# Projecting the queries once and spreading their rows by transfers in a cross-attention, recurrence and expert kernel

## The chip, the cores and the metric

The kernel runs on all 8 cores of one Trainium2 chip. Core 2b+h works on sequence b of the batch and on half h of its 256 tokens. There is one launch, and the cores exchange nothing. The metric is the device time of the slowest core in microseconds (us); the runs before the change gave 285.14, 285.56 and 286.85 us, a median of 285.56.

## The reference

Three blocks with residuals follow each other. In short:

```
x = x + cross_attention(layernorm(x), ctx)      # 16 heads of 16, 256 queries, 4096 keys of width 256
x = x + gated_recurrence(layernorm(x))          # scan over the 256 tokens
x = x + experts(layernorm(x))                   # 8 experts, top 2, and a shared one
cross_attention: q = xn@Wq+bq; k,v = ctx@Wkv+bkv; softmax(q k^T / 4 with mask) v @ Wout + bout
```

Everything is in float32. The change touches the cross-attention alone.

## The kernel before, in words

**Front.** The context comes in 8 chunks of 512 tokens (`load_chunk`, L311, two buffers). ScalarE rounds a chunk to its high part (`split_high`, L929), and VectorE (chunks 0 to 3) or GpSimd (4 to 7) computes the low part (`split_low`, L1111 and L436). TensorE projects keys and values in three passes each, high by high and the two mixed ones (`project_keys` L566, `project_values` L577). Keys go to `kp`, as a high part by ScalarE (`key_high`, L935) and a low part by VectorE (`key_low`, L1116).

**Keys and queries by heads.** For the scores, each pair of heads needs its rows at partitions 0 and 64: 3 helper rows (ones, mask, maxima) and 3 times 16 rows with the parts of the head, high, high and low for keys, high, low and high for queries. For the keys SyncE sends them from `kp` into one of six half slots `kslot`, six transfers at a time (`key_rows`, L316; `piece` L324 for the first two pairs, as soon as their chunks are there; `fill` L329 for the others). For the queries TensorE itself makes the spread layout `qall`: the weights are copied three times into a wide, zeroed tile `wqx` (L449 by GpSimd), and each of the 8 pairs is projected by itself (`project_queries`, L590). ScalarE rounds the result (L946), GpSimd masks it (L440), and VectorE subtracts (L1122).

**Maxima.** The softmax needs the maximum of each row first. A unit is one or two blocks of 512 keys: TensorE fills one or two PSUM banks (`unit`, L606) and VectorE reduces them (`read_unit`, L1127). Units alternate between two places in PSUM, so that one may be filled only when the unit two before is read. The order of the first units is that of `FIRST_PIECES` (L58); 28 units of two blocks are woven into the front: after the keys of chunk c, half i and the values of chunk c-2 come `WOVEN[c, i]` units, and `TRAIL` (L62) says how many come behind the last values. Each of these stretches, for c = 3 to 7 and i = 0, 1, is called step (c, i) here. When the last unit of a pair is read, its maxima are split by GpSimd, turned by TensorE (`turn_max`, L634) and copied into `qall` by ScalarE.

**Loop.** `LOOP` (L67) is an order written out by hand, one string for each pair: S are the scores of 256 keys (L644), whose exponential ScalarE takes (L1004), P the product with the values (`weigh`, L661), W and s units of two blocks and of one, T the turning of a pair's sum, X `turn_max`. In the last string D stands for five drained pieces of work: three weight matrices are centred (`centre`, L674), the output of the first 14 heads is turned (`turn_on`), and multiplied by the output weights (`wout`). In all there are 128 S and 128 P; 200 blocks are left for the loop, as 69 W and 62 s. Scores have two places in PSUM, so S waits for the exponential two steps back.

**Behind the loop** come the last pair's output, the recurrence and the experts, which the change leaves alone.

The order of the transfers is SyncE's program (L345 to L406): each waits in line behind the one before it, and behind what that one waits for.

Of the kernel before, what the change touches and what calls it, by code (L numbers as in the profile page):

```python
# [16 lines left out]
P = 128  # L17
B, T, D = 4, 256, 256
S = 4096
# [16 lines left out]
K_PARTS = (0, 0, 1)  # L36
SLOTS = 6
# [25 lines left out]
PRE_UNITS = sum(WOVEN.values()) + sum(TRAIL.values())  # L63

# [3 lines left out]
    "sSWSsPWSSsPWSPSsWSPPSsWSPPsSWSPsSWPPSsWSPPsSWSPsX",  # L68
    "WPSsSWPPsSWSsPSWSsPPWSsPPWSSsPPWSTSPWSsPPSWSsPPWSSsPWX",
    "sPSWSsPPWSsSPWSsPSWPTSSWPPsSWPPsSWSPPSWsSPPWSsPSWSPsX",  # L70
    "WPsSSWPPsSWSPPsSWSPPTSWSPPSWsSPPSWSsPPWSSsPWSsPSWX",
    "sPPWSSsPPWSsSPWSsPSWSsPPWSsPPWSSTPWSsPPWSSsPPWSsPSWSPsX",
    "WPsSSWPPsSWSsPSWSsPPWSsPPWSSTPWSsPPSWSsPPWSSsPPWSsSPWX",
    "sPSWSsPPWSSsPPWSsSPPWSsSPPWSsSPPWsSPSWSsPSWSPPSX",
    "PTSSDPPPSSDPPSSTDPPSSPPSSDPPSSDPPSSPPSSPPPP",
)
DRAINED = ("centre0", "centre1", "centre2", "turn_on", "wout")


def make_units():  # L80
# [7 lines left out]
    at, count = left[0], {k: 0 for k in "SPTXD"}  # L88
    for what in "".join(LOOP):
        if what in "Ws":  # L90
            n = 2 if what == "W" and at + 1 < PAIRS * BLOCKS else 1
            order.append(("U", len(units)))
            units.append((at, n))
            at += n
            continue
        if what == "T":
            order.append(("U", len(units)))
# [4 lines left out]
    assert at == PAIRS * BLOCKS and count == {"S": STEPS, "P": STEPS, "T": PAIRS - 1, "X": PAIRS - 1, "D": len(DRAINED)}  # L102
# [8 lines left out]

DRAIN_TURNS = [n for n in range(LAST_BLOCKS + 1, len(UNITS))]

# [3 lines left out]
def build(nc, x, ctxT_in, mask, carry_in, Wq, Wk, Wv, Wout, wlast_in, cols_in, rows_all, AqT, AkT, AvT, AoT, gateT, guT, downT, out):  # L117
    with ExitStack() as top:
# [11 lines left out]

        x_sb = sb("x_sb", [P, NQ, D])
# [8 lines left out]
        cols = sb("cols", [P, NC + PAIRS + 4])  # L140
        bk_col, bq_col, low_col = cols[:, 0:NC], cols[:, NC:NC + PAIRS], cols[:, NC + PAIRS:NC + PAIRS + 1]
        half_rows, not_first = cols[:, NC + PAIRS + 1:NC + PAIRS + 3], cols[:, NC + PAIRS + 3:NC + PAIRS + 4]
        zerob = sb("zerob", [P, P], BF16)
        scratch = ExitStack()
        q_high = [sb(f"q_high{i}", [P, T], F32R, scope=scratch) for i in range(2)]
# [12 lines left out]
        q_cut = [sb(f"q_cut{i}", [P, T], scope=scratch) for i in range(2)]  # L158
# [3 lines left out]
        sb("behind_q_cut", [P, P])  # L162
# [50 lines left out]
        scratch = ExitStack()  # L213
        wqx = sb("wqx", [P, NC, PAIRS * P], scope=scratch)
        scratch.close()
# [67 lines left out]
        LATE = (8 + HPB) * 16  # L283

# [23 lines left out]

        @block.sync
        def _(sp):  # L310
            def load_chunk(c):  # L311
# [63 lines left out]
            for half in range(2):  # L375
                sp.wait_ge(sem("v_proj"), 2 * (NCH - 2 + 2 * half))
                copy_aux(half, 4 + half)
                fill(2, half)
            sp.dma_start(wout_sb[:, :, :], Wout).then_inc(sem("wout_loaded"), 16)
# [29 lines left out]
        def _(pool):  # L409
# [18 lines left out]

            def inverse_root(name, n):
# [10 lines left out]
            def query_cut(pair):  # L440
                pool.wait_ge(sem("q_high"), pair + 1)
                if pair >= 2:
                    pool.wait_ge(sem("q_done"), pair - 1)
                pool.tensor_scalar(q_cut[pair % 2][:, :], q_high[pair % 2][:, :].bitcast(F32), low_col, 1.0, ALU.mult,
                                   ALU.mult).then_inc(sem("q_cut"), 1)

            pool.wait_ge(sem("wq_loaded"), 16)
            pool.wait_ge(sem("wqx_zero"), 1)
            for r in range(len(K_PARTS)):  # L449
                pool.tensor_copy(wqx[:, :, :].rearrange("p c (h e) -> p c h e", e=ROW)[:, :, :, AUX + HD * r:AUX + HD * (r + 1)],  # L450
                                 wq_sb[:, :, :].rearrange("p c (h e) -> p c h e", e=HD)).then_inc(sem("wqx_ready"), 1)
# [4 lines left out]
            pool.wait_ge(sem("cols_loaded"), 16)  # L456
# [23 lines left out]
            def constants():  # L480
                made = sem("made")
                for m, v in ((spread, 0.0), (starts, 0.0), (block_mask, 1.0)):
# [11 lines left out]
                                   pattern=[[HD, HP], [0, HD]], channel_multiplier=-1).then_inc(sem("consts"), 1)  # L494

                pool.wait_ge(sem("bc_loaded"), 32)
# [49 lines left out]
        def _(pe):  # L546
# [43 lines left out]
            def project_queries(pair):  # L590

                if pair >= 2:
                    pe.wait_ge(sem("q_done"), pair - 1)
                for c in range(NC):
                    m = pe.matmul(ps[:, 6 + pair % 2, 0:T], wqx[:, c, pair * P:(pair + 1) * P], sxnT[:, c, :],  # L595
                                  start=c == 0, stop=c == NC - 1)
# [9 lines left out]
            def unit(n):  # L606
# [4 lines left out]
                else:  # L611
                    pe.wait_ge(sem("q_done"), PAIRS)
# [3 lines left out]
                for g in range(g0, g0 + blocks):  # L616
                    pair, b = divmod(g, BLOCKS)
                    if g in PIECE_START:
# [67 lines left out]
            def drain(what):  # L686
                if what == "turn_on":
                    pe.wait_ge(sem("on_ready"), 1)
                    turn_tiles("drained", 4, on)
                elif what == "wout":  # L690
                    pe.wait_ge(sem("onT_ready"), 1)
                    pe.wait_ge(sem("wout_loaded"), 16)
                    for t in range(NQ):
                        for c in range(NC):
                            m = pe.matmul(ps[:, 4, t * D:(t + 1) * D], onT[:, c, t * P:(t + 1) * P], wout_sb[:, c, :],
                                          start=c == 0, stop=c == NC - 1)
                    m.then_inc(sem("drained"), 1)
                else:
                    centre(int(what[-1]))
# [10 lines left out]
            pe.wait_ge(sem("wqx_ready"), len(K_PARTS))  # L710
# [701 lines left out]
```

## Time and profile before

| what | before |
| --- | --- |
| median of 3 runs | 285.56 us |
| profiled execution, its own time | 284.0 us |
| its span, slowest core | 282.3 us (cores 281.1 to 282.3) |
| granted TensorE clock | 1.00 on all cores |
| busy: PE, DVE, ACT, POOL | 96%, 76%, 65%, 15% |
| chain that ended last | PE 81%, DVE 10%, DMA 3%, ACT 3% |

PE is TensorE's matmuls, PEld its weight loads, DVE VectorE, ACT ScalarE, POOL GpSimd, SP SyncE with its queue SPq. The time of an execution is a little above its span, since something lies around it: 1.7 us here. Matmuls are pipelined, so that a group of them has a duration longer than the distance to the next. The span falls into the start (to 18.9 us), the front with the projections (to 80.9 us), the loop (to 240.5 us) and the rest.

### The profile page before, as it was taken

What the parts mean: (1) busy time and instruction counts of PE and PEld (TensorE: products, weight loads), DVE (VectorE), ACT (ScalarE), POOL (GpSimd) and SP (SyncE); (2) the same over time, 40 slices, a digit from 0 to 9 for tenths busy, and PEclk for the clock granted to TensorE, in tenths of its full rate; (3) what the DMA queues carried; (4) which work ended last, traced back from release to release, by engine and by line L of the source; (5) the groups of instructions that cost most, each with busy time, mean ns of one, the idle gap of its engine ahead of it and who ended that gap; (6) DMA issues with size and microseconds to landing.
All of it is one profiled execution on the core that took longest, in us unless ns stands there. A gap on an engine that the chain in (4) does not pass through costs nothing.

```text
span 282.3 us, 5964 instructions; the slowest of 8 cores (281.1 to 282.3 us)
## 1 busy us (share of the span) xinstructions
PE 270.0 (96%) x2430; PEld 168.5 (60%) x2430; DVE 214.3 (76%) x308; ACT 183.6 (65%) x243; POOL 42.5 (15%) x72
## 2 busy tenths in 40 slices
PE   6889999988999999999999999999999999998996
PEld 2468888766765555555565555555564655675554
DVE  3595588887999999899988999998986250577451
ACT  2465644422269887887889887888888777463141
POOL 7443437300005000002000000000000000106000
DMA  5645334220369852369986515500000000000000
GB/s 143 223 126 159 111 130 136 70 78 30 101 118 204 210 111 70 74 137 281 235 183 131 102 23 103 111 2 0 2 2 0 3 2 0 2 0 0 2 1 19
DMA packets 9883, 24.26 MB, mean 86 GB/s; under 512 B 3016, under 2 KB 5640, under 8 KB 8424
## 3 DMA queue, kind: packets, MB, share of 16 engines
q1 hardware_dynamic: 9568, 23.62, 34.1%
q8 instruction: 19, 0.31, 0.5%
q10 hardware_dynamic: 288, 0.27, 0.5%
q14 instruction: 8, 0.07, 0.1%
HBM read 10.93 MB, written 0.13 MB: 39 GB/s over the span
## 4 chain that ended last, share of the span: by engine, by line
PE 81%; DVE 10%; DMA 3%; ACT 3%; issue 2%; POOL 1%; SPq 0%; ACTq 0%; DVEq 0%
PE ps L670 21%; PE ps L603 17%; PE ps L656 12%; PE ps L573 8%; DVE pm L1139 7%; PE ps L586 7%; PE ps L548 3%; PE ps L884 3%; DMA ctx_raw<-in_ctxT 3%; PE ps L595 3%; PE ps L902 1%; ACT pT L1004 1%; PE ps L683 1%; PE ps L564 1%; PE ps L842 1%
## 5 line engine op out<-in xcount | busy, mean ns | idle before, releaser
L1139 DVE TENSOR_REDUCE pm<-ps 128x2 f32<-128x1024 f32 (+1 forms) x159 | 154.4, 1011 | 13.5 <-PE ps L603 11.9
L1004 ACT ACTIVATE pT<-ps 128x1024 f32<-128x1024 f32 x128 | 124.5, 1023 | 26.9 <-PE ps L656 23.8
L603 PE MATMUL ps<-kslot,qall 51*128 51x512 f32 x256 | 69.8, 456 | 2.9 <-DVE pm L1139 2.3
L670 PE MATMUL ps<-pT,vall 128*17 128x256 f32 x1024 | 70.5, 383 | 0.1
L656 PE MATMUL ps<-qall,kslot 51*128 51x256 f32 x512 | 57.4, 297 | 0.9 <-ACT pT L1004 0.7
L656 PEld LDWEIGHTS ps<-qall,kslot 51*128 51x128 f32 x512 | 44.5, 185 | 17.0 <-ACT pT L1004 7.5
L603 PEld LDWEIGHTS ps<-kslot,qall 51*128 51x128 f32 x256 | 29.3, 184 | 28.8 <-DVE pm L1139 19.4
L670 PEld LDWEIGHTS ps<-pT,vall 128*17 128x17 f32 x1024 | 22.0, 96 | 26.5 <-issue 7.7
L476 POOL CAST mt<-nm 128x4 fp32r<-128x4 f32 x8 | 1.5, 190 | 150.2 <-DVE nm L1145 150.2
L937 ACT ACTIVATE kp<-ps,cols 128x512 fp32r<-128x512 f32 x16 | 11.0, 689 | 18.3 <-PE ps L573 18.3
L924 ACT ACTIVATE vall<-ps 128x512 f32<-128x512 f32 x16 | 9.9, 621 | 16.0 <-PE ps L586 16.0
L564 PE MATMUL ps<-identb 128*128 128x512 bf16 x58 | 17.0, 441 | 2.4 <-POOL identb L417 2.4
L586 PE MATMUL ps<-wv_high,ctx_high 128*128 128x256 f32 x64 | 18.8, 294 | 0.0
L586 PE MATMUL ps<-wv_high,ctx_low 128*128 128x256 f32 x64 | 18.1, 283 | 0.0
L586 PE MATMUL ps<-wv_low,ctx_high 128*128 128x256 f32 x64 | 18.0, 282 | 0.0
L573 PE MATMUL ps<-ctx_high,wk_high 128*128 128x512 f32 x32 | 13.9, 434 | 0.7 <-DVE ctx_low L1113 0.7
L1119 DVE SCALAR_TENSOR_TENSOR kp<-ps,cols,kp 128x512 fp32r<-128x512 f32 x16 | 11.8, 744 | 2.8 <-ACT kp L937 2.8
L586 PEld LDWEIGHTS ps<-wv_high,ctx_high 128*128 128x128 f32 x64 | 12.2, 190 | 1.5 <-issue 1.1
L573 PE MATMUL ps<-ctx_high,wk_low 128*128 128x512 f32 x32 | 12.5, 391 | 0.0
L573 PE MATMUL ps<-ctx_low,wk_high 128*128 128x512 f32 x32 | 12.5, 391 | 0.0
L586 PEld LDWEIGHTS ps<-wv_high,ctx_low 128*128 128x128 f32 x64 | 12.2, 190 | 0.4
L564 PEld LDWEIGHTS ps<-identb 128*128 128x128 bf16 x58 | 6.3, 111 | 10.2 <-issue 4.3
(202 smaller groups left out, 256.8 us busy)
## 6 DMA issues: line engine op xcount, KB each, us to landing
kslot<-kp SPq DMA_DIRECT2D x72, 128.0 KB, 4.0
ctx_raw<-in_ctxT SPq DMA_DIRECT2D x8, 512.0 KB, 4.2
kslot<-kp SPq DMA_DIRECT2D x42, 64.0 KB, 2.4
gu<-in_guT SPq DMA_DIRECT2D x1, 2304.0 KB, 13.8
wd<-in_downT SPq DMA_DIRECT2D x1, 1152.0 KB, 14.4
kslot<-kp SPq DMA_DIRECT2D x12, 32.0 KB, 1.9
bc<-in_rows SPq DMA_DIRECT2D x1, 288.0 KB, 3.9
wlast<-in_wlast SPq DMA_DIRECT2D x1, 258.0 KB, 6.4
```

The costliest lines, as they stand in the source:

```text
L548: return pe.matmul(dst, src, idt, start=True, stop=True, is_transpose=True, **k)
L564: pe.matmul(ps[:, bank, :], identb[:, :], identb[:, :].unsqueeze(1).broadcast_to([P, 4, P]), start=True, stop=True)
L573: m = pe.matmul(ps[:, key_bank(c) + g, :], wk[wi][:, dc, g * P:(g + 1) * P], part[:, dc, :], start=n == 0, stop=n == len(SPLIT_PASSES) - 1)
L586: m = pe.matmul(ps[:, half, j * D:(j + 1) * D], part[:, dc, t * P:(t + 1) * P], wv[wi][:, dc, :], start=n == 0, stop=n == len(SPLIT_PASSES ...
L603: return pe.matmul(ps[:, bank, :], qall[rows, pair, qt * P:(qt + 1) * P], kslot[half_slot(pair, kc // 4)][rows, kc % 4 * CH:(kc % 4 + 1) * ...
L656: m = pe.matmul(ps[:, score_bank(s) + a, j * T:(j + 1) * T], kslot[half_slot(pair, kt // 16)][rows, kt % 16 * P:(kt % 16 + 1) * P], qall[r ...
L670: m = pe.matmul(ps[32 * i:32 * i + HD + 1, 7, 0:T], vall[:, 2 * pair + i // 2, 2 * u + i % 2, :], pT[s % PROBS][:, i, :], start=u == 0, st ...
L924: return act.activation(dst, src, ACT.Copy)
L937: act.activation(kp[g][:, 0, c * CH:(c + 1) * CH], ps[:, key_bank(c) + g, :], ACT.Identity, bias=bk_col[:, g:g + 1]).then_inc(sem("k_high" ...
L1004: act.activation(pT[s % PROBS][:, :, :], ps[:, score_bank(s):score_bank(s) + 2, :].rearrange("p a (j t) -> p (a j) t", j=2), ACT.Exp, scal ...
L1119: dve.scalar_tensor_tensor(out=kp[g][:, 1, cols], in0=ps[:, key_bank(c) + g, :], scalar=bk_col[:, g:g + 1], in1=kp[g][:, 0, cols].bitcast( ...
L1139: dve.tensor_reduce(pm[:, g0:g0 + blocks], ps[:, bank:bank + blocks, :], AX.X, ALU.max).then_inc(sem("unit_read"), 1)
```

## The change

- The queries are projected with the plain weights, 128 columns of heads at a time, so twice and not 8 times. ScalarE and VectorE make `q_high` and `q_low` from that, each with 2 instructions of the same shape as the 8 before. `wqx` and its copies, and GpSimd's `query_cut`, are gone; `qall` is zeroed instead of `wqx`, and GpSimd sets its two rows of ones.
- The rows of `qall` are sent. Six transfers for pair 0 stand in ScalarE's program, 4 ahead of `key_high(2, 0)` and 2 behind it. Six for pair 1 are SyncE's. For pairs 2 to 7, SyncE writes both parts to DRAM with two transfers and reads them back with six.
- SyncE's order: `load_chunk(4)` now stands behind the first piece; the first 4 chunks' rows of pair 1 come as one piece of 6 transfers and not as two of 6; the rows of the mask's second half come later; `bc` and `carry` are loaded behind the fills of pair 2.
- TensorE's order: the values of chunk 0 stand ahead of and behind the queries, then both halves of the keys of chunk 2.
- The units of the front stay 28: two behind each step, and one more between the keys and the values of steps (6, 0) and (6, 1), where before steps (6, 1) and (7, 0) had three in a row. `TRAIL` has the same entries, and `turn_max(0)` stands ahead of unit 27 and of the last values in both kernels.
- GpSimd's second pair of `slot_ones` moves ahead of `split_low(5)`. The addition of `bout` to `x_sb` moves from VectorE to GpSimd, behind the loop's start.
- `LOOP` is another order of the same work: 70 W and 60 s. The first D stands in the seventh string ahead of X, and the two pieces of output have letters of their own, O and U.

The diff, cut (layout of SBUF, host code, and renamed letters are left out):

```diff
+Q_PARTS = (0, 1, 0)
-FIRST_PIECES = [(0, 0, 2), (1, 0, 2), (0, 2, 4), (1, 2, 4), (0, 4, 6), (0, 6, 7), (0, 7, 8), (1, 4, 6), (1, 6, 8)]
+FIRST_PIECES = [(0, 0, 2), (0, 2, 4), (1, 0, 4), (0, 4, 6), (0, 6, 7), (0, 7, 8), (1, 4, 6), (1, 6, 8)]
-WOVEN = {(3, 0): 2, (3, 1): 2, (4, 0): 2, (4, 1): 2, (5, 0): 2, (5, 1): 2, (6, 0): 2, (6, 1): 3, (7, 0): 3, (7, 1): 2}
-TRAIL = {(6, 0): 2, (6, 1): 2, (7, 0): 2, (7, 1): 0}
+BEHIND_KEYS = {(6, 0): 1, (6, 1): 1}
+WOVEN = 2
+TRAIL = {(6, 0): 2, (6, 1): 2, (7, 0): 2}
 LOOP = (
...
-    "sPSWSsPPWSSsPPWSsSPPWSsSPPWSsSPPWsSPSWSsPSWSPPSX",
-    "PTSSDPPPSSDPPSSTDPPSSPPSSDPPSSDPPSSPPSSPPPP",
+    "sPSWSsPPSWSsPPWSSsPWSsPSWSsPPWSsPPSWSsPPWSsSPWSPPSDX",
+    "PTSSPPSDSPPSTSDSPPPSSPPSOSPPSSPPSUSSPPPPP",
 )
+        def query_rows(a, r, part):
+            row = ROW * a + AUX + HD * r
+            return qall[row:row + HD, 2:PAIRS, :].bitcast(F32), q_parts[part].rearrange("(c a e) t -> a e c t", a=2, e=HD)[a][:, 2:PAIRS, :]
+        def own_rows(pair, a, r):
+            head, row = HD * (2 * pair + a), ROW * a + AUX + HD * r
+            return qall[row:row + HD, pair, :].bitcast(F32), (q_high, q_low)[Q_PARTS[r]][head:head + HD, 0, :].bitcast(F32)
 SyncE:
-            sp.dma_start(bc[:, :], rows_all.partition_broadcast(P)).then_inc(sem("bc_loaded"), 16)
-            sp.dma_start(carry[:, :], carry_in).then_inc(sem("bc_loaded"), 16)
             sp.wait_ge(sem("mask_ready"), 1)
             mask_rows(0)
+            piece(0, 0, 2)
             load_chunk(4)
-            piece(0, 0, 2)
+            load_chunk(5)
+            second_rows()                       # 6 transfers, own_rows(1, a, r)
             copy_aux(0, 2)
-            piece(1, 0, 2)
-            load_chunk(5)
+            piece(0, 2, 4)
             load_chunk(6)
-            piece(0, 2, 4)
+            for part, tile in enumerate((q_high, q_low)):
+                sp.wait_ge(sem("q_low" if part else "q_high"), NC)
+                sp.dma_start(q_parts[part]..., tile[:, :, :].bitcast(F32)).then_inc(sem(f"q_written{part}"), 16)
+            piece(1, 0, 4)
+            mask_rows(1)
             load_chunk(7)
-            piece(1, 2, 4)
-            sp.wait_ge(sem("q_done"), PAIRS)
-            mask_rows(1)
             copy_aux(1, 3)
+            for a in range(2):
+                for r, part in enumerate(Q_PARTS):
+                    sp.wait_ge(sem(f"q_written{part}"), 16)
+                    sp.dma_start(*query_rows(a, r, part)).then_inc(sem("q_rows_rest"), 16)
             piece(0, 4, 6)
 GpSimd:
+            pool.wait_ge(sem("q_zero"), 1)
+            for a in range(2):
+                pool.memset(qall[ROW * a:ROW * a + 1, :, :].bitcast(F32), 1.0).then_inc(sem("q_ones"), 1)
-            for r in range(len(K_PARTS)):
-                pool.tensor_copy(wqx...)
-            for pair in range(PAIRS):
-                query_cut(pair)
             split_low(4)
+            pool.wait_ge(sem("q_proj"), NC)
+            slot_ones(1)
             split_low(5)
-            pool.wait_ge(sem("q_done"), PAIRS)
-            slot_ones(1)
 TensorE:
+            project_values(0, 0)
             pe.wait_ge(sem("ln1T_ready"), 1)
-            project_queries(0)
...
+            for g in range(NC):
+                project_queries(g)
             project_values(0, 1)
+            for g in range(NC):
+                project_keys(2, g)
             for c in range(3, NCH):
                 for i in range(2):
                     project_keys(c, i)
+                    for _ in range(BEHIND_KEYS.get((c, i), 0)):
+                        unit(n)
                     project_values(c - LAG, i)
-                    for _ in range(WOVEN[c, i]):
+                    for _ in range(WOVEN):
                         unit(n)
   in unit(n): first unit of pairs 0 and 1 waits for q_rows0, q_rows1; of pair 2 for q_rows_rest
 ScalarE:
-            query_high(0) to query_high(7) among the rest
             split_high(3)
+            values(0, 0)
+            for g in range(NC):
+                query_high(g)
+            first_rows(0)                       # 4 transfers of q_high, pair 0
             key_high(2, 0)
+            first_rows(1)                       # waits for q_low, 2 transfers
 VectorE:
-            query(0) to query(7)
+            query_low(0)
             split_low(3)
+            query_low(1)
             key_low(2, 0)
-            dve.tensor_tensor(x_sb ... bout_bc ..., ALU.add)          # now GpSimd's, in constants()
```

## Rows read from the trace of the kernel before

**Rows 1.** Stages: length, then busy us (instructions) of PE, PEld, DVE, ACT, POOL; clock, DMA.

```profile
18.88:31.62 12.74, 12.74 (x69) 11.20 (x69) 7.45 (x13) 7.25 (x13) 4.03 (x8) 1.00 0.46 132
31.62:53.54 21.92, 21.92 (x134) 17.47 (x132) 18.97 (x20) 10.62 (x17) 10.77 (x5) 1.00 0.34 105
53.54:80.86 27.32, 24.99 (x155) 19.25 (x154) 24.02 (x23) 8.79 (x15) 2.80 (x3) 1.00 0.32 84
80.86:216.90 136.04, 134.98 (x1535) 75.17 (x1534) 124.61 (x149) 114.70 (x131) 7.63 (x29) 1.00 0.48 105
216.90:240.46 23.56, 22.64 (x255) 12.65 (x256) 6.30 (x14) 17.03 (x20) 0.00 (x0) 1.00 0.01 2
```

**Rows 2.** The chain of waits around the queries: start us, us, what.

```profile
18.88 1.97 PE ps L595 x8
...
22.23 1.86 PE ps L595 x8
25.52 1.73 PE ps L595 x8
...
35.22 1.58 PE ps L573 x6
```

**Rows 3.** What the query projection's engine waited for, by line L595.

```profile
  ACT sxnT L924: 0.9, 1
```

**Rows 4.** VectorE and GpSimd at the first low parts: start us, us, engine, line.

```profile
8.82 1.80 POOL L450 COPY wqx<-wq_sb 128x512 f32<-128x512 f32 x3 [2.48 <-issue]
10.00 1.69 DVE L1113 TENSOR_TENSOR ctx_low<-ctx_raw,ctx_high 128x1024 fp32r<-128x1024 f32 x1 [3.93 <-ACT ctx_high L924]
18.62 1.21 DVE L1113 TENSOR_TENSOR ctx_low<-ctx_raw,ctx_high 128x1024 fp32r<-128x1024 f32 x1
```

**Rows 5.** The chain of waits in steps (6, 1) and (7, 0), and at the front's end.

```profile
57.20 1.57 PE ps L573 x6
58.77 1.43 PE ps L586 x12
...
60.67 1.24 DVE pm L1139
...
76.20 4.67 DVE pm L1139 x4
```

**Rows 6.** VectorE from step (6, 0) on, by line and shape: count, busy us, mean ns, idle.

```profile
L1139 DVE TENSOR_REDUCE pm<-ps 128x2 f32<-128x1024 f32 x18 | 21.0, 1218 | 2.0 <-PE ps L603 1.9
L1119 DVE SCALAR_TENSOR_TENSOR kp<-ps,cols,kp 128x512 fp32r<-128x512 f32 x4 | 3.0, 752 | 1.6 <-ACT kp L937 1.6
```

**Rows 7.** Transfers of the whole run: count, KB each, median us from issue to landing.

```profile
ctx_raw<-in_ctxT SPq DMA_DIRECT2D x8, 512.0 KB, 4.2
kslot<-kp SPq DMA_DIRECT2D x42, 64.0 KB, 2.4
kslot<-kp SPq DMA_DIRECT2D x12, 32.0 KB, 1.9
```

**Rows 8.** Two stretches of SyncE's timeline, the issues of transfers.

```profile
20.61 3.63 SPq L321 DMA_DIRECT2D kslot<-kp  x6
...
87.16 1.72 SPq L383 DMA_DIRECT2D akx<-in_AkT  x1
```

**Rows 9.** Waits in the loop to 215 us: total us, times, longest.

```profile
ACT pT L1004 <- PE ps L656: 18.8, 39, 1.0
PEld ps L603 <- DVE pm L1139: 14.8, 35, 0.6
```

**Rows 10.** The chain of waits from the last maxima to the loop's end.

```profile
216.16 0.53 issue
...
219.15 1.06 PE ps L683 x4
232.62 1.92 PE ps L695 x8
...
238.50 1.96 PE ps L670 x32
```

More of the change, by code:

```diff
@@ L87, in make_units @@
     assert left == list(range(left[0], PAIRS * BLOCKS))
-    at, count = left[0], {k: 0 for k in "SPTXD"}
+    at, count = left[0], {k: 0 for k in "SPTXDOU"}
     for what in "".join(LOOP):
@@ L91, in make_units @@
             n = 2 if what == "W" and at + 1 < PAIRS * BLOCKS else 1
-            order.append(("U", len(units)))
+            order.append(("unit", len(units)))
             units.append((at, n))
@@ L96, in make_units @@
         if what == "T":
-            order.append(("U", len(units)))
+            order.append(("unit", len(units)))
             units.append(("turn", count["T"]))
@@ L101, in make_units @@
         count[what] += 1
-    assert at == PAIRS * BLOCKS and count == {"S": STEPS, "P": STEPS, "T": PAIRS - 1, "X": PAIRS - 1, "D": len(DRAINED)}
+    assert at == PAIRS * BLOCKS and count == {"S": STEPS, "P": STEPS, "T": PAIRS - 1, "X": PAIRS - 1, "D": 3, "O": 1, "U": 1}
     return units, order
@@ L157, in build @@
         scratch = ExitStack()
-        q_cut = [sb(f"q_cut{i}", [P, T], scope=scratch) for i in range(2)]
+        q_low = sb("q_low", [P, NC, T], F32R, scope=scratch)
         scratch.close()
@@ L427, in _ @@
             slot_ones(0)
+            pool.wait_ge(sem("q_zero"), 1)
+            for a in range(2):
+                pool.memset(qall[ROW * a:ROW * a + 1, :, :].bitcast(F32), 1.0).then_inc(sem("q_ones"), 1)
+            pool.wait_ge(sem("q_ones"), 2)
             def inverse_root(name, n):
@@ L496, in constants @@
                 pool.wait_ge(sem("bc_loaded"), 32)
+                pool.wait_ge(sem("ln1_normed"), NQ)
+                pool.tensor_tensor(x_sb[:, :, :], x_sb[:, :, :], bout_bc.unsqueeze(1).broadcast_to([P, NQ, D]),
+                                   ALU.add).then_inc(sem("xb_ready"), 1)
                 for i, by in ((0, -1.0 / HD), (1, -1.0), (2, 1.0 / HD)):
@@ L617, in unit @@
                     pair, b = divmod(g, BLOCKS)
+                    if b == 0 and pair < 2:
+                        pe.wait_ge(sem(f"q_rows{pair}"), Q_ROWS)
+                    if g == 2 * BLOCKS:
+                        pe.wait_ge(sem("q_rows_rest"), Q_ROWS)
                     if g in PIECE_START:
@@ L684, in centre, with turn_others, weigh_others @@
                 m.then_inc(sem("drained"), 1)
[L686 to L699, printed above, removed]
+            def turn_others():
+                pe.wait_ge(sem("on_ready"), 1)
+                turn_tiles("drained", 4, on)
+            def weigh_others():
+                pe.wait_ge(sem("onT_ready"), 1)
+                pe.wait_ge(sem("wout_loaded"), 16)
+                for t in range(NQ):
+                    for c in range(NC):
+                        m = pe.matmul(ps[:, 4, t * D:(t + 1) * D], onT[:, c, t * P:(t + 1) * P], wout_sb[:, c, :],
+                                      start=c == 0, stop=c == NC - 1)
+                m.then_inc(sem("drained"), 1)
             pe.wait_ge(sem("ident_ready"), 1)
@@ L734, in _ @@
                     project_values(c, i)
-                    for _ in range(TRAIL[c, i]):
+                    for _ in range(TRAIL.get((c, i), 0)):
                         if n == PRE_UNITS - 1:
@@ L744, in _ @@
                     weigh(i)
-                elif what == "U":
+                elif what == "unit":
                     unit(i)
@@ L748, in _ @@
                     turn_max(i + 1)
+                elif what == "D":
+                    centre(i)
+                elif what == "O":
+                    turn_others()
                 else:
-                    drain(DRAINED[i])
+                    weigh_others()
             keep_warm(WARM["acc"], 5)
@@ L1165, in _ @@
             key_low(1, 1)
-            query(0)
-            query(1)
+            query_low(0)
             split_low(3)
+            query_low(1)
             key_low(2, 0)
-            for pair in range(2, PAIRS):
-                query(pair)
             key_low(2, 1)
-            dve.wait_ge(sem("bc_loaded"), 32)
-            dve.tensor_tensor(x_sb[:, :, :], x_sb[:, :, :], bout_bc.unsqueeze(1).broadcast_to([P, NQ, D]),
-                              ALU.add).then_inc(sem("xb_ready"), 1)
             n = 0
@@ L1179, in _ @@
                     key_low(c, i)
-                    for _ in range(WOVEN[c, i]):
+                    for _ in range(BEHIND_KEYS.get((c, i), 0) + WOVEN):
                         read_unit(n)
@@ L1195, in centre @@
                                   ALU.subtract).then_inc(sem("centred"), 1)
-            read_unit(DRAIN_TURNS[0])
-            centre(0)
-            centre(1)
-            read_unit(DRAIN_TURNS[1])
-            centre(2)
+            for what, i in ORDER[ORDER.index(("unit", LAST_BLOCKS)) + 1:]:
+                if what == "unit":
+                    read_unit(i)
+                elif what == "D":
+                    centre(i)
             dve.wait_ge(sem("centred"), 2)
```

123 lines of the change are left out of this document (48 added, 75 removed).

## The prediction

> **What bounds the kernel now.** I read the stages first [rows 1]. TensorE's clock is 1.00 in all of them, so no stage is slow for its clock. In the stretch with the query projections and in the six steps behind it TensorE is busy for the whole of 12.74 and 21.92 us, and VectorE, ScalarE and GpSimd are not: what leaves TensorE there leaves the time. From 53.54 to 80.86 us VectorE has 24.02 of 27.32 us, and the chain of waits goes through its maxima [rows 5]: step (6, 1) waits 1.24 us for one, step (7, 0) for another, and the front ends with four in a row. In the loop TensorE (134.98 of 136.04) and VectorE (124.61) hold each other: weight loads of units wait 14.8 us for VectorE, and ScalarE waits 18.8 us for scores [rows 9]. Behind the last unit TensorE alone is full, 22.64 of 23.56 us [rows 1].
>
> **The queries.** The chain has four stretches of two projections, 1.97, 1.86, 1.73 and one more like the last, 7.29 us in all [rows 2]. One stays, so 5.56 us go. Ahead of the first TensorE waited 0.9 us for ScalarE's copy [rows 3], into which the values of chunk 0 now fall; their operands come from work finished before. I lay the new order out. The turning of the tokens ends 0.9 us ahead of 18.88, at 18.0. The first low part takes 1.69 us beside GpSimd's copies into `wqx`, the same operation 1.21 us alone [rows 4]; the chunk's projection hangs on it. GpSimd's memsets instead come earlier and should be over, so I take 0.48 us (bounds 0 and 0.48): 17.5. Then values 1.43 [rows 5], queries 1.73, values 1.43 and two halves of keys at 1.57 put step (3, 0) at 25.2. Before, step (3, 1) began at 35.22 [rows 2] and a step takes 57.20 - 53.54 = 3.66 us [rows 1, 5], so (3, 0) began at 31.56. **Gain 6.3 us.**
>
> The new wait in it: `key_high(2, 0)` stands behind four issues of transfers in ScalarE's program, and step (3, 0) needs its low part. No row shows an issue of ScalarE for such rows; SyncE's take 3.63 / 6 = 0.6 us [rows 8], the slowest row 1.72. At 0.6 they run from 21.2 to 23.6, when the key projection is barely done: nothing is lost. At 1.72 some 4 us would be; I take 0, by the row with the same 16-partition shape. Queued behind them are `values(0, 1)` and `key_high(2, 1)`, wanted later still. The six subtractions, the masks and the `x_sb` addition that go from VectorE and GpSimd lay beside TensorE's full stretch and are worth nothing. GpSimd's addition runs while it only waits for maxima, and is used at the loop's end.
>
> **The supply.** SyncE now works without a pause from about 20.1 us, when the first keys are ready. By 0.6 us an issue: the first piece to 23.7; chunk 4 issued at 24.3 and landed 4.2 us later [rows 7], at 28.5, just before ScalarE comes to it; chunk 5, pair 1's six rows, two copies, the next piece to 33.3, landed 2.4 us later at 35.7. Unit 4 wants it at 25.2 + 2 x 3.66 + 3.0 = 35.5. The six transfers of `piece(1, 0, 4)` end at 38.7; priced by the larger context chunk they land at 42.9, wanted at 42.8. Then the mask, chunk 7 and the six reads from DRAM end at about 46.5, and `piece(0, 4, 6)` lands near 52.5 for unit 16 at 55.3: 2.8 us to spare. Pair 0's rows, issued by 25.5, would land 1.9 us later, as the 32 KB transfers do [rows 7], wanted at 28.2. GpSimd's second `slot_ones`, now ahead of `split_low(5)`, still leaves over 1 us to step (5, 0). So several margins are zero to 0.7 us, and TensorE, once late, gives all the later ones room: the largest delay counts, not their sum. **Loss 0.7 us**, bounds 0 and 2. The later load of `bc` and the DRAM round trip are covered by some 30 us to their first use in the loop.
>
> **The weave.** Three units in a row made TensorE wait for VectorE in steps (6, 1) and (7, 0): 5.25 and 5.27 us against 3.66 [rows 5]. After, steps (6, 0) and (6, 1) have a unit between keys and values. VectorE needs 0.75 for a key part and 3 x 1.22 for units [rows 6], 4.4 us, and TensorE 4.0. Laying banks and reads out, the third unit of (6, 0) still waits some 0.4 us, and the four steps take 4.75, 4.6, 3.65 and 3.6, where they took 3.66, 5.25, 5.27 and about 3.7. **Gain 1.3 us**, bounds 0.5 and 2.
>
> **The loop.** One unit's instruction less, 70 W and 60 s; the runs of P are as many, 69 in the first seven strings of both. W directly behind W, where VectorE must wait for the filling, comes 4 times and not 2. **Loss 0.3 us.** No row prices an order; 2% of 136.04 either way, 2.7 us, is my bound, several times that count.
>
> **The loop's end.** Before, TensorE stood in front of the last X, the chain showing 0.53 us of nothing [rows 10], and the first D of 1.06 us came later. Now that D stands there: half of it is hidden, and X comes about 0.5 us later. The others stand between single S, where ScalarE has an exponential to do, and not behind two; O and U likewise. O needs VectorE's work on the output, about 3 us behind the third D, and comes some 4 behind. The stretch cannot lose more than D's 1.06 and TensorE's 0.92 of idleness [rows 1, 10], about 2 us, and nothing if X's delay passes through. **Gain 1.5 us**, nearer the upper end, since TensorE's work of 1.06 does leave a stretch that it fills. U's 1.92 and the closing products [rows 10] stay.
>
> **Sum**, against the profiled execution's 284.0: 6.3 - 0.7 + 1.3 - 0.3 + 1.5 = 8.1, so 275.9. That execution stands 1.56 below the median of the runs, which I add: **277.4 us**, its own range 274.3 to 280.3.
>
> **A page against this.** The rows of pair 0 are issued when chunks 4 and 5 move: in the profile the same kind of transfer lands in 1.9 us on average and a chunk in 4.2 [rows 7]. The Trainium skill (DMA: Bandwidth & Descriptors, Issuing engines are not separate DMA queues) says that transfers started by different engines run on the same 16 DMA engines and interleave, so ScalarE's program saves issue time alone. By that rule the rows would land with the chunk, and the first rival below would hold; no row here shows two such queues at once.
>
> **Rivals.**
> 1. *Rows and pieces come late.* If pair 0's rows take a chunk's 4.2 us, they land at 29.7 and unit 0 loses 1.5; if SyncE's issues take 0.75 and not 0.6, the 22 from 20.1 on, up to unit 4's piece, add 3.3 to the 0.2 by which it is late already. 3.5 us in place of 0.7: 280.2. For it: margins near zero; against it: TensorE's own delays give room. 12%.
> 2. *The loop gives it back.* TensorE and VectorE are both nearly full there, and a poorer order costs 2.7 us: 277.4 + 2.4 = 279.8 to 280.5. Against it: the same instructions and runs. 10%.
> 3. *The queries are not what holds the front.* If the chunks set the steps' pace, only weave and end remain, 1.3 + 1.5 - 0.3: 283.1, no change. Against it: a chunk's load takes 4.2 us [rows 7], two can be under way, TensorE needs 7.3 for a chunk, and it never waited for one in the six steps [rows 1]. 6%.
> 4. *Slower:* SyncE's six reads for pairs 2 to 7, each of 96 KB and scattered over 16 partitions, hold the queue in front of `piece(0, 4, 6)`. At the slowest issue of the rows, 1.72 us [rows 8], they add 6.7 us, 3.9 past the margin of 2.8: 281.3. From about 2.5 us each all 8.1 are gone; at 3 us it is 289. Nothing in the rows reaches that. 4%.
>
> **The numbers.** 68% for the forecast. A change under 1% (2.9 us) can't be told from none here. Faster than 282.7: the forecast and rivals 1 and 2, less 2% for their far ends, 0.88. Within 1%: rival 3 and that 2%, 0.08. Slower: rival 4, 0.04. The range reaches from 274.0, with the weave, the end and the loop at the good ends of their bounds, to 281.5, which takes in the first two rivals.
>
> **What would show it.** Line of the query projection with 8 matmuls for 32, and step (3, 0)'s keys near 25.2; the last unit of the front read near 74 and not at 80.86; in the loop as many us as now; the loop's end near 240.46 - 8.1 = 232.4. Wrong if TensorE's units wait for transfers in the steps (3, 0) to (5, 0), if the front's gain is found again as waits of maxima in the loop, or if steps begin late for a chunk's low part.

## The result, and the profile after

The changed kernel takes **282.42 us** (median of 4 runs, 280.71 to 282.81) beside 285.65 us for the kernel before on the same chip: a ratio of **0.9882, 95% interval 0.9852 to 0.9912**. It is faster by 1.2%, 3.2 us of the 8.1 that the prediction had, and the time lies above the predicted range, 274.0 to 281.5. Some executions of five kernels below ran slower, mostly with one die at a lower granted clock; those kernels' medians are of the others, as every ratio is. The profiled execution took 282.77 us; its slowest core is core 2, span 281.0 us, and all rows below are of that core unless another is named.

First the start: the timeline (start us, us, engine and line, what, count, and in brackets the idle time before and what ended it).

```profile
17.88 1.89 PE L606 MATMUL ps<-sxnT,wq_sb 128*128 128x256 f32 x8
...
24.69 0.47 PE L587 MATMUL ps<-ctx_high,wk_high 128*128 128x512 f32 x1 [0.74 <-DVE kp L1134]
...
32.79 0.50 PE L587 MATMUL ps<-ctx_high,wk_high 128*128 128x512 f32 x1 [0.74 <-POOL ctx_low L462]
...
19.82 3.21 ACTq L987 DMA_DIRECT2D qall<-q_high  x4
...
19.11 4.90 SPq L335 DMA_DIRECT2D kslot<-kp  x6
24.05 1.08 SPq L328 DMA_DIRECT2D ctx_raw<-in_ctxT  x2
```

Eight matmuls of the queries stand where [rows 2] had four stretches of eight, and step (3, 0) begins at 24.69, against 31.56 before and 25.2 predicted; as a mean of eight cores it begins at 24.9, against 30.9. But it has waited 0.74 us for the low keys, and step (4, 0), at 32.79, as long again for GpSimd's low part of chunk 4. The waits from 25 to 80 us (waiting engine and line, what it waited for: us in total, times, longest):

```profile
DVE pm L1154 <- PE ps L613: 6.6, 8, 3.7
...
PE ps L613 <- DMA kslot<-kp: 3.3, 1, 3.3
...
PE ps L587 <- DVE kp L1134: 0.7, 1, 0.7
PE ps L587 <- POOL ctx_low L462: 0.7, 1, 0.7
```

The 3.3 us are one wait, that of unit 8 for `piece(1, 0, 4)`; VectorE, which reads the units, idles through it. The other cores wait there too, 1.5 to 3.0 us. The chain of waits (start us, us, what) shows it in its place, and what comes after:

```profile
39.65 6.79 DMA kslot<-kp
46.43 0.25 issue
46.68 0.82 PE ps L613 x4
47.50 2.86 PE ps L587 x6
50.36 1.57 PE ps L600 x12
...
52.60 1.57 PE ps L587 x6
...
57.35 1.60 PE ps L587 x6
...
62.13 1.58 PE ps L587 x6
...
65.80 1.58 PE ps L587 x6
...
74.29 4.67 DVE pm L1154 x4
```

The last transfer of the piece takes 6.79 us from its issue to land. Then six matmuls of keys take 2.86 us where the same six take 1.57 five microseconds later. The windows show the clock (stretch and length; busy us and instructions of PE, PEld, DVE, ACT, POOL; granted clock, DMA share, GB/s):

```profile
36.00:42.00 6.00, 6.00 (x34) 4.62 (x35) 4.89 (x5) 2.77 (x4) 3.29 (x3) 1.00 1.04 250
42.00:46.00 4.00, 1.41 (x12) 1.20 (x11) 1.32 (x2) 1.30 (x2) 1.82 (x1) 1.00 0.97 138
46.00:48.00 2.00, 1.32 (x5) 0.83 (x6) 0.78 (x1) 0.00 (x0) 0.00 (x0) 0.79 0.44 162
48.00:50.00 2.00, 2.00 (x6) 1.58 (x5) 1.57 (x2) 0.00 (x0) 0.00 (x0) 0.50 0.32 73
50.00:52.00 2.00, 2.00 (x15) 1.77 (x16) 0.75 (x1) 0.72 (x2) 0.00 (x0) 0.85 0.89 184
...
79.13:214.95 135.82, 134.98 (x1540) 74.92 (x1540) 124.69 (x147) 114.32 (x130) 8.50 (x28) 1.00 0.52 109
214.95:237.63 22.68, 22.68 (x251) 12.90 (x252) 6.51 (x15) 17.57 (x21) 0.39 (x2) 1.00 0.01 2
```

From 36 to 46 us the DMA engines are full. TensorE is busy for 1.41 of 4.00 us, and behind that its granted clock goes to 0.50, the level of 1.2 GHz, for some 3 us. Six of the eight cores show such a fall there; before, in the same stretch, it was 1.00. What is in the queues is told by the issues from 30 to 46 us (count, KB each, median us to landing):

```profile
ctx_raw<-in_ctxT SPq DMA_DIRECT2D x2, 512.0 KB, 5.6
kslot<-kp SPq DMA_DIRECT2D x6, 128.0 KB, 6.4
kslot<-kp SPq DMA_DIRECT2D x6, 64.0 KB, 2.2
q_parts<-q_high SPq DMA_DIRECT2D x1, 256.0 KB, 5.3
q_parts<-q_low SPq DMA_DIRECT2D x1, 256.0 KB, 5.6
```

I call **front's end** the start of the memset that clears the accumulator, right behind the front's last unit. It is 79.88 to 81.04 us on the eight cores before, mean 80.30, and 77.07 to 79.13 after, mean 77.85: 2.5 us earlier and not 6.9. From there to pair 7's last maxima before took 134.9 to 135.0 us on every core, after 135.6 to 137.1. From these maxima to the last product it is 24.5 before and 22.7 after. Behind that, cores 0, 1 and 3 take 41.8 to 41.9 us, as before; core 2 takes 43.37, its granted clock being 0.67 from 254 to 258 us, and cores 4 to 7 take 42.5, with a clock of 0.81 for some 3.5 us near 272.

### The profile page after: what moved, and what is told of

It reads as the page before. It is cut to its first block, busy times and chain, and to the rows that moved or that the text cites. A ratio compares the mean times of both kernels' runs of the same rounds, so it can differ in the third digit from the quotient of the medians.

```text
span 281.0 us, 5899 instructions; the slowest of 8 cores (277.7 to 281.0 us)
## 1 busy us (share of the span) xinstructions
PE 268.0 (95%) x2406; PEld 165.9 (59%) x2406; DVE 209.6 (75%) x300; ACT 180.9 (64%) x237; POOL 41.3 (15%) x64
## 4 chain that ended last, share of the span: by engine, by line
PE 72%; DVE 12%; DMA 7%; SPq 3%; POOL 2%; ACT 2%; issue 2%; DVEq 0%; POOLq 0%
PE ps L684 22%; PE ps L613 16%; PE ps L670 13%; DVE pm L1154 5%; DMA ctx_raw<-in_ctxT 4%; PE ps L587 4%; PE ps L562 3%; SPq L335 3%; PE ps L897 3%; DMA kslot<-kp 2%; PE ps L600 2%; DVE kp L1134 2%; PE ps L915 1%; PE ps L578 1%; PE ps L697 1%
## 5 line engine op out<-in xcount | busy, mean ns | idle before, releaser
L1019 ACT ACTIVATE pT<-ps 128x1024 f32<-128x1024 f32 x128 | 124.9, 1023 | 25.2 <-PE ps L670 22.4
L462 POOL TENSOR_TENSOR ctx_low<-ctx_raw,ctx_high 128x1024 fp32r<-128x1024 f32 x4 | 9.6, 2391 | 27.5 <-ACT ctx_high L937 27.4
```

What stands on the lines that cost most here:

```text
L462: pool.tensor_tensor(ctx_low[c % PARTS][:, :, :], ctx_raw[c % RAW][:, :, :], ctx_high[c % PARTS][:, :, :].bitcast(F32), ALU.subtract).then ...
L1019: act.activation(pT[s % PROBS][:, :, :], ps[:, score_bank(s):score_bank(s) + 2, :].rearrange("p a (j t) -> p (a j) t", j=2), ACT.Exp, scal ...
```

## Experiments

My theory was that the queries are worth what I said, that the transfers give it back (unit 8's idle time, then the clock), and that the loop's order costs a little and its end gains. The rivals: the loop's order eats the gain; or the clock falls by itself. Ratios are each kernel's to the kernel before on the same chip, whose median stands under "before"; "front" is the front's end as a mean of eight cores, "loop" its two stretches.

| kernel | median us | before | ratio, 95% interval | front | loop |
|---|---|---|---|---|---|
| after, again | 281.96 | 284.46 | 0.9917 (0.9887 to 0.9947) | 77.7 | 136.0 + 22.7 |
| piece first | 279.67 | 284.46 | 0.9839 (0.9799 to 0.9880) | 75.0 | 136.1 + 22.7 |
| writes behind | 279.05 | 284.46 | 0.9821 (0.9788 to 0.9854) | 75.0 | 136.1 + 22.7 |
| dummy matmuls | 280.30 | 284.46 | 0.9850 (0.9822 to 0.9878) | 77.3 | 136.0 + 22.7 |
| split piece | 279.84 | 283.70 | 0.9869 (0.9834 to 0.9905) | 76.2 | 136.3 + 22.7 |
| old loop order | 282.41 | 284.46 | 0.9931 (0.9902 to 0.9961) | 78.1 | 135.1 + 24.5 |
| two fixes | 279.19 | 284.46 | 0.9814 (0.9783 to 0.9845) | 74.6 | 135.9 + 22.7 |
| three fixes | 280.26 | 284.46 | 0.9843 (0.9811 to 0.9875) | 75.3 | 135.1 + 23.5 |
| two fixes, old weave | 280.23 | 283.70 | 0.9868 (0.9831 to 0.9905) | 75.8 | 135.6 + 22.7 |
| and old loop: queries alone | 281.23 | 283.70 | 0.9913 (0.9879 to 0.9947) | 76.1 | 135.0 + 24.5 |
| ScalarE's reads | 278.66 | 284.46 | 0.9788 (0.9745 to 0.9831) | 74.5 | 135.7 + 22.7 |
| the same, again | 278.39 | 284.45 | 0.9785 (0.9749 to 0.9821) | 74.9 | 135.8 + 22.7 |
| orders together | 278.84 | 283.70 | 0.9821 (0.9769 to 0.9874) | 74.4 | 135.9 + 22.7 |
| rows split | **278.26** | 284.45 | **0.9778 (0.9751 to 0.9806)** | 74.4 | 135.8 + 22.7 |
| rows on GpSimd | 278.81 | 284.45 | 0.9797 (0.9758 to 0.9836) | 75.1 | 136.0 + 22.7 |

### After again, and what stands ahead of the piece

> The kernel after, unchanged, beside the three that follow on the same chip, so that each edit can be held against it. Every theory: ratio to before 0.985 to 0.991; unit 8 idle some 2 to 3.3 us and the granted clock at 0.50 near 48 us on most cores.

The expected picture came back: the granted clock fell in 46 to 52 us on cores 0, 1, 2, 3, 4 and 6. The ratio, 0.9917, lies just above the range.

```diff
 piece(0, 2, 4)                          # piece first
+piece(1, 0, 4)
 load_chunk(6)
 # q_parts[0], q_parts[1] written
-piece(1, 0, 4)
```

> One change to the kernel after: SyncE issues pair 1's first four chunks of key rows (piece(1,0,4)) ahead of chunk 6 and of the two query writes to DRAM, so right behind piece(0,2,4). Theory (the transfers give the gain back): the piece's rows land in about 4 instead of 6.4 us and start 1.6 us earlier, unit 8's idle time of 3.3 us goes to under 0.5, the granted clock no longer falls to 0.50 at 48 us, the front's last unit is read 3 to 4.5 us earlier than 79.1 (core 2), and the time is 279 to 280 us, if pair 2's rows then don't hold the loop's first units. Rival 1 (the new loop order ate the gain): the front gets earlier, but the time stays near 282.4. Rival 2 (the clock falls by itself): idle gone, clock still about 0.7 in 46 to 52 us, time near 281.

```diff
 load_chunk(6)                           # writes behind
-# q_parts[0], q_parts[1] written
 piece(1, 0, 4)
 mask_rows(1)
 load_chunk(7)
+# q_parts[0], q_parts[1] written
```

> One change to the kernel after: the two writes of the queries to DRAM (256 KB each) are issued behind chunk 7 instead of between chunk 6 and piece(1,0,4). Chunk 6 still stands ahead of the piece. If the writes are what fills the queue: the piece lands in about 5 us, unit 8 idles about 1 us instead of 3.3, time about 280 to 280.5. If chunk 6 and the piece's own doubled size are: idle falls only by the 1 us of the two issues, to about 2.3, the clock still falls, time 281.5 to 282.4.

```diff
-FIRST_PIECES = [..., (0, 2, 4), (1, 0, 4), ...]      # split piece
+FIRST_PIECES = [..., (0, 2, 4), (1, 0, 2), (1, 2, 4), ...]
```

> One change to the kernel after: pair 1's first four chunks of rows go in two pieces of two chunks again (twelve transfers of 64 KB instead of six of 128 KB), in the same place behind the two writes. If the merged piece's size is what made it late: its first half lands 2 us earlier, unit 8's idle time falls from 3.3 to under 1.5, and the time by 1 to 1.5 us to a ratio near 0.985. If the writes ahead of it fill the queue (as the run with the writes moved says): the first half is late all the same, idle 2 us or more, twelve issues instead of six push the later pieces back by 3.6 us, ratio 0.990 or more.

The issues of core 2 from 30 to 46 us with the piece first:

```profile
kslot<-kp SPq DMA_DIRECT2D x6, 128.0 KB, 4.0
```

The same with the writes behind, where chunk 6 stands ahead of the piece:

```profile
ctx_raw<-in_ctxT SPq DMA_DIRECT2D x2, 512.0 KB, 4.8
kslot<-kp SPq DMA_DIRECT2D x6, 128.0 KB, 4.3
```

And with the piece split, in which the eighteen transfers are three pieces:

```profile
kslot<-kp SPq DMA_DIRECT2D x18, 64.0 KB, 2.4
```

Each edit alone shortens the landing (6.4 before it), and none of the three kernels shows the fall of the clock in 46 to 52 us on any core (two cores of the split one fell in 54 to 58). With the writes behind, chunk 6 still stands ahead of the piece; units wait for key rows for 0.2 us on core 2 and up to 1.3 on others, where about 1 was expected, and the time is under what I had expected: the **writes** are enough to make the piece late. In the kernel with the split piece the writes still stand ahead, and my expectation of 0.990 or more was wrong: its first half needs half the bytes and is there in time on all cores. Its twelve issues leave the front's end at 76.2 and not 75.0: on core 2 chunk 7 is issued behind them at 46.09 us, for 41.62 in after, and TensorE waits 1.5 us for work that hangs on it. All three fit the sum of bytes in the queues when unit 8's rows are wanted; one transfer that is slow by its nature does not fit. Bytes and the time of issue were not separated. The first rival is out: with the loop's order untouched, 2.7 us of the front came back, and with the piece first or the writes behind the time fell by 2.3 and 2.9 us against after's second run (on another chip, where the kernel before has the same median).

### The clock

```diff
 if b == 0 and pair == 1:
+    keep_warm(9, bank)       # nine matmuls of 512 columns into the unit's own bank
     pe.wait_ge(sem("q_rows1"), Q_ROWS)
```

> One change to the kernel after: nine dummy matmuls of 512 columns (some 2 us of TensorE) stand in unit 8, behind its wait for the bank and ahead of its wait for pair 1's first rows, into the bank that the unit then overwrites. The stall stays; only TensorE is not idle in it. Theory: the granted clock stays at 1.00 in 46 to 52 us, the keys behind unit 8 take 1.57 instead of 2.86 us, and the time falls by 1 to 1.7 us, to about 281. Rival (the clock falls by the supply of power or the die, not by the idle time): clock and time as after, 282.4, or slower by up to 1 where rows had come earlier.

The windows of core 4, as above:

```profile
46.00:48.00 2.00, 2.00 (x12) 1.75 (x13) 2.00 (x2) 0.47 (x1) 0.00 (x0) 1.00 0.17 29
48.00:50.00 2.00, 2.00 (x14) 1.46 (x13) 1.44 (x3) 1.26 (x3) 0.00 (x0) 1.00 0.74 197
50.00:52.00 2.00, 2.00 (x12) 1.28 (x11) 1.83 (x3) 1.21 (x2) 1.41 (x1) 1.00 0.59 106
```

All eight cores stay at 1.00 there. The transfers are those of after, so the fall comes of TensorE's idle time. The time fell by 1.7 us against after's second run, though one core began late in the profiled run (front's end 81.94, the other seven 75.8 to 77.7, mean 76.6): of the 2.7 us that moving the writes brings, some 1.1 is the clock.

### The loop and the weave

```diff
-    "WsSSWSsPSWSsPPWSSsPPWSsPPWSsPSWSsPPWSSsPWSPsSWSPsX",    # and the seven others
+    "sSWSsPWSSsPWSPSsWSPPSsWSPPsSWSPsSWPPSsWSPPsSWSPsX",
```

> One change to the kernel after: the order of the work in the loop (scores, products, row maxima, turns, centring) is that of the kernel before, its fourth and fifth work of the tail being the turn of the other heads and the product with Wout. Theory: the loop's first seven pairs get 0.5 to 0.9 us shorter, the loop's end 1.5 to 1.6 longer: 283 to 283.5 us. Rival 1 (the new loop order ate the gain): under 281. The front is that of after and reads its last unit at the same 77 to 79 us.

The eight strings are those of before, the fourth and fifth D written O and U. The time is under the 283 to 283.5 that was expected. The first rival falls here too: with the old order the first stretch is 135.1 and the end 24.5, as before, and its two stretches add up to 0.9 us more than after's; the ratio is 0.9931 beside 0.9917, the intervals overlapping, so that the time alone does not show it. By the stages of this and the next two kernels with an old order, the new one costs 0.6 to 0.9 us in the seven pairs and gains 1.8 at the end.

```diff
+# two fixes, strings 1 to 6 of before, 8 of after, and as the seventh:
+    "sPSWSsPPWSSsPPWSsSPPWSsSPPWSsSPPWsSPSWSsPSWSPPSDPX",
```

> As two_fixes, and the loop's first seven strings of order from the kernel before (with the first centring and one product moved ahead of the last turned maxima as in after), the eighth from after. Theory: the stretch from the accumulator's memset to pair 7's last maxima falls from 135.8 to 136.5 us to about 135.0, the loop's end stays at 22.7, so 0.8 to 1.2 us less than two_fixes. Rival (the loop's first pairs cost more because pair 2's rows come late, whatever the order): under 0.3 us less.

The first stretch did fall, to 135.1; the end grew to 23.5, for one product more had stayed for it. The cost and the gain of the new order are partly one thing: work that was moved out of the end. Together they take 158.7 us, beside 158.6 in two fixes: nothing is gained. The time is 1.1 us longer, but the intervals overlap, and in the profiled run core 1 waited 2.9 us for key rows and its clock fell behind that.

```diff
-BEHIND_KEYS = {(6, 0): 1, (6, 1): 1}
-WOVEN = 2
+WOVEN = {(6, 1): 3, (7, 0): 3}          # elsewhere 2; units behind the values
```

> As two_fixes, with the units of the front as before: the third unit of step (6,1) and of (7,0) stand behind the values again, none behind the keys of (6,0) and (6,1). Theory (the weave is worth the 1.3 us that the prediction took): the accumulator's memset comes 1.0 to 1.6 us later than two_fixes' 73.6 to 75.6, and the time is 0.3 to 0.6% longer, a ratio of about 0.985. Rival (late rows hold the front's end, so the order of the units is worth nothing): memset and time as two_fixes, within 0.3 us.

The front's end came 0.9 us later than in two_fixes on the seven cores without a fall of the clock (75.5), 1.2 on all: the weave counts, near the 1.3 that was said.

> As old_weave, and the loop's order of before as well: what is left of the change is the queries' part, with chunk 4 and the two writes moved. Theory (the queries are worth their 6.3 us less about 0.7 of supply): memset at 74.7 to 76.5 against 79.9 to 81.0 before, loop 135.0, loop's end 24.5, span 5 us under before on cores that start on time, ratio 0.981 to 0.986. Rival (the front is bound elsewhere, by VectorE's reads or the key rows, and gives back half of it): memset at 77 or later, ratio 0.99 or more.

On the six cores without a fall of the clock in the front the end is 75.4, 4.9 us ahead of before; on all eight it is 76.1, 4.2 ahead. The ratio missed its range and stands where the rival had it, since the slowest core decides: two cores still waited, 1.5 us each, and fell to a clock of 0.50, and a third was at 0.71 from 254 to 258 us.

### Chunk 4, the reads and pair 0's rows

```diff
+load_chunk(4)                            # two fixes: this and the writes behind
 piece(0, 0, 2)
-load_chunk(4)
```

> Two changes to the kernel after: the two writes of the queries to DRAM behind chunk 7, and chunk 4 ahead of the six row transfers of piece(0,0,2) in SyncE's queue. Theory (chunk 4 came late behind six issues of 0.6 to 0.8): no core's TensorE waits for GpSimd's low part of chunk 4 over 0.2 us (it waited 1.2 to 2.0 on some), the front's last unit is read at 73.6 to 75 on all cores that start on time, and the ratio to before is 0.975 to 0.980, 0.5 to 1 us less than with the writes alone moved. Rival (the wait only moves on: unit 0 then waits for piece(0,0,2), or DVE's reads bound the front): as with the writes alone, 0.982.

The rival held: the wait for GpSimd's low part of chunk 4 is gone on all cores, the time that of the writes alone. Here is where it went, on core 1. Its timeline of ScalarE:

```profile
20.14 3.69 ACTq L987 DMA_DIRECT2D qall<-q_high  x4
23.88 0.69 ACT L950 ACTIVATE kp<-ps,cols 128x512 fp32r<-128x512 f32 x1 [3.27 <-PE ps L587]
```

Its waits from 9 to 76 us:

```profile
PE ps L613 <- DMA kslot<-kp: 1.3, 1, 1.3
PE ps L587 <- DVE kp L1134: 1.2, 1, 1.2
```

Its issues from 19 to 27 us:

```profile
qall<-q_high ACTq DMA_DIRECT2D x4, 16.0 KB, 3.6
```

Four row issues of ScalarE take 3.69 us here; the eviction of chunk 2's keys stands behind them, VectorE's low part behind that, and TensorE waits 1.2 us. The wait is 1.0 to 1.3 us on four cores and 0.3 to 0.4 on the others. The rows land in 3.6 us, with chunk 4 on its way (2.6 to 3.7 on the eight cores), where in after, issued ahead of chunk 4, they took 2.2 on the same core (2.1 to 2.6).

```diff
 split_high(4)                            # ScalarE's reads: two fixes, SyncE's six reads gone, and
+if c == 6:
+    for r, part in enumerate(Q_PARTS):
+        act.wait_ge(sem(f"q_written{part}"), 16)
+        act.dma_start(*query_rows(i, r, part)).then_inc(sem("q_rows_rest"), 16)
```

> As two_fixes, and the six reads of the query rows from DRAM are issued by ScalarE's queue within step 6, not by SyncE's. Theory (SyncE's issues hold back pair 2's rows at the loop's start): these rows are issued up to 3.6 us earlier, the loop's first stretch loses its wait of 0.5 to 1.2 us on the cores that have one, and ScalarE's six issues cost nothing at the front's end: 0 to 1 us less than two_fixes. Rival (ScalarE's issues delay its evictions in steps 6 and 7, which TensorE waits for): up to 2 us more.

Orders together adds the edit of piece first to it.

> The orders together: chunk 4 ahead of piece(0,0,2), piece(1,0,4) ahead of chunk 6, the writes behind chunk 7, the six reads on ScalarE's queue in step 6. Theory: unit 8's last wait of about 1 us (it is left where the piece stands behind chunk 6) goes under 0.3, memset at 73.5 to 75, ratio 0.974 to 0.979. Rival (chunk 6, now six issues later, holds step 6): a wait of 0.5 us or more ahead of the keys of (6,0), time as with ScalarE's reads alone or longer.

> The kernel act_reads again, with more rounds and as the base for the two that follow. Ratio to before 0.976 to 0.982; the keys of step (3,0) begin 0.7 to 1.7 us after the low keys' wait starts, ScalarE's four row issues take 2.5 to 3.7 us.

ScalarE issuing the reads took 0.2 us off the loop's first stretch and cost nothing at the front's end; the ratio is lower in both runs, within the intervals. The piece moved forward as well took the wait for it to 0.3 us or less on all cores, as expected, but brought nothing more: 0.9821, where 0.974 to 0.979 was said.

```diff
-first_rows(0)                            # rows split: four issues
+first_rows((0, 0), (0, 2))
 key_high(2, 0)
-first_rows(1)
+first_rows((1, 0), (1, 2), (0, 1), (1, 1))
```

> As act_reads, but ScalarE issues only two of pair 0's six query rows ahead of the eviction of chunk 2's first keys and four behind it. Theory (ScalarE's issues, 0.6 to 0.9 each while SyncE's queue issues too, hold that eviction and with it the keys of (3,0)): those keys come 0.5 to 1.7 us earlier and at the same distance on all cores; unit 0 may wait for the last two rows instead, up to 1.2 us. Net 0 to 0.7 us less on the slowest core. Rival (unit 0's rows decide): the wait moves to unit 0 in full, time as act_reads or up to 0.5 more.

ScalarE's timeline on core 1:

```profile
19.93 1.33 ACTq L981 DMA_DIRECT2D qall<-q_high  x2
22.75 1.14 ACTq L981 DMA_DIRECT2D qall<-q_high  x2
23.93 1.21 ACTq L981 DMA_DIRECT2D qall<-q_low  x2
```

The wait for the low keys fell to 0.3 us on all eight cores (0.3 to 1.1 in the run before it); unit 0 waited for its rows on core 4 (1.0 us). The front's end came 0.6 us earlier in the mean, the median time moved by 0.1, inside the spread. It has the lowest median, 2.2% under before, and is clear of after, whose intervals begin at 0.9852; from the three above it with ScalarE's reads it can't be told.

```diff
+for a, r in ((1, 0), (1, 2), (0, 1), (1, 1)):       # GpSimd, ahead of split_low(4); ScalarE keeps two
+    pool.dma_start(*own_rows(0, a, r)).then_inc(sem("q_rows0_pool"), 16)
```

> As act_reads, but four of pair 0's six query rows are issued by GpSimd's own queue, two by ScalarE's. Theory: the keys of (3,0) come 0.5 to 1.7 us earlier; what GpSimd's issues take and how its rows land no run has shown: if they land by 26.5 us (core time) unit 0 does not wait and the slowest core gains 0.5 to 1.5 us, ratio 0.973 to 0.977; if they hold GpSimd's low part of chunk 4 or land 2 us later, it is as act_reads or up to 2 us longer.

With four rows on GpSimd's queue the wait for the low keys is 0.3 us too, but the transfers of the pieces were late on several cores (waits of 1.1 to 2.2 us on seven), and the time is no better.

## Why the prediction was wrong

- **The queries, 6.3 us: right.** Step (3, 0) began at 24.69 for 25.2, and 6.0 us earlier as a mean of eight cores. On core 2 two things offset each other in it: the values of chunk 0 began at 16.37 for 17.5, since the chunk came early there, and then came the wait for the low keys. The queries alone moved the front's end by 4.9 on six cores and 4.2 on all, where 6.3 - 0.7 = 5.6 was said.
- **ScalarE's four issues, 0: wrong, and small.** The price from [rows 8], 0.6 each, held on some cores only: four took 2.46 to 3.21 us on the eight cores of after, and up to 4.01 once chunk 4 was on its way. Cost: 0.74 us on core 2, 0.3 to 0.5 on three others, none on four.
- **The supply, 0.7 us with bounds 0 and 2: this step failed.** The term measured 4.8 us on core 2, 1.5 to 4.8 on the eight cores, mean 2.9 (waits for low keys, chunk 4 and unit 8). `piece(1, 0, 4)`, said to land at 42.9, landed at 46.43, 3.5 us late. Its six issues ended at 40.27 for 38.7, and from there it took 6.2 us to land for 4.2. The 4.2 was taken from a median of the whole run [rows 7], for a stretch in which the DMA engines are full. The DRAM round trip was priced by its own first use ("covered by some 30 us") and not by what its 512 KB do to the transfers behind them. The 1.6 us at the issues are their price: 31 of SyncE's from 19.11 us on took 21.2 us, 0.68 each and not 0.6. The rest of the 4.8 is that TensorE came 1.2 us earlier than forecast. "The largest delay counts, not their sum" held: SyncE's queue ran without a pause whatever TensorE did, and 0.74, 0.74 and 3.3 us on core 2 are one lateness that grows to the piece's 4.8.
- **The clock: no term at all.** I noted 1.00 in every stage and did not ask what a wait does to it. Keys of 2.86 for 1.57 us, 1.3 us for the step; by the dummy matmuls some 1.1 to 1.7.
- **The weave, 1.3 us: nearly right.** Four steps of 4.75, 4.78, 3.67 and some 3.5 where 4.75, 4.6, 3.65 and 3.6 were said; taken out, 0.9 to 1.2 us.
- **The loop, -0.3, and its end, +1.5: nearly right as a sum, 1.2.** By the experiments -0.6 to -0.9 and +1.8; in the profiled run of after -1.3 and +1.8. Of both, one product of 0.5 us only moved: the seven strings hold 109 P and not 108.
- **Rivals.** The first (rows and pieces late, 280.2) named the right place, and its longer issues are nearly half of the piece's delay; it was too small, since it took 4.2 us for a landing and left out writes and clock. The fourth looked at the six reads; it was the two writes. The second and third are out.
- **The rule weighed against the row:** with chunk 4 ahead of them, pair 0's rows landed in 3.6 us on core 1, and in 2.2 issued ahead of it. That transfers of different engines interleave, as the Trainium skill says (DMA: Bandwidth & Descriptors, Issuing engines are not separate DMA queues), agrees with this once the chunk moves. But the rows came later, not with the chunk, which took 5.4 us there, so that part of the prediction's reading of the rule was too strong. In after it does not decide, as the chunk is issued at 24.05, behind the rows.
- **The range.** Its lower end does not come out of the bounds that were named for it: 277.4 - 0.7 - 0.5 - 2.7 is 273.5 and not 274.0. Nothing hangs on it here.

With supply mended the sum nearly holds. In rows split the front's end is 5.9 us earlier, the loop costs 0.8 and its end gives 1.8: 6.9, measured 6.2. What is left is that the slowest of eight cores decides: their fronts end between 73.2 and 75.7 us, and the mean span of the profiled runs fell by 7.0 us, from 281.6 to 274.6, the longest by 6.2. In several of the runs one core began late or fell in clock once (in the run with dummy matmuls, chunk 0's keys); why chunk 0 lands late on one core was not tried, and why the clock of one die (cores 4 to 7) stood at 0.81 from 17 to 28 us and longer in after, with TensorE busy, and again near 272, and at 0.67 on core 2 near 256 us, stays open: after's second run had neither, and its ratio is no lower.

## What to carry to other kernels

Price a transfer by what lands behind it, not only by when its own data are wanted, and price its landing from a stretch that is as full as the one it will move in. Where many issues stand in one queue, a small error in the price of one grows with their number: 0.08 us on 31 were 2.5. A wait costs more than its length if TensorE's clock falls behind it, as it did here behind waits of 1.5 to 3.3 us; matmuls into a bank that is overwritten anyway kept it up. When a stage gets shorter, first lay out the issue order of the queue that feeds it.

## What I had not expected of the hardware

- When two engines issue, single issues are slow and not all of them. Of SyncE's first six in after one took 0.99 to 1.78 us on every core, the one under way when ScalarE's first began; the chain of core 2 (start us, us, what) shows its neighbours at the usual price, though ScalarE still issued beside them:

```profile
19.11 0.54 SPq L335
...
19.70 1.78 SPq L335
...
21.52 0.59 SPq L335
```

In the kernel before, single issues of up to 1.97 us stand in SyncE's queue near 87 us, where ScalarE issues none. So whether it is the two queues or the transfers then on their way was not separated.

- A core's clock may fall to 0.50 behind a wait of 1.5 to 3.3 us and not on its neighbour with nearly the same (core 0 of after stayed at 1.00 with 3.0 us, core 7 fell with 1.5).
